# One kernel, one change: where the small vector steps of a head-attention loop stand among its block maxima

## The chip, the cores and the metric

The kernel runs on one core of a Trainium2 chip. The metric is the device time of the whole program in microseconds (us); lower is better. The engines named below are TensorE (PE in the profile, with PEld for its weight loads), VectorE (DVE), ScalarE (ACT), GpSimd (POOL) and SyncE (SP), which issues the DMAs here. The engines run their own instruction streams and meet at semaphores only.

## The reference

Two transformer layers on x of 32 sequences, 100 tokens, 256 features, with a context of 32 x 1444 x 256. Layer 0 has cross attention with a top-54 clip and a mixture of experts; layer 1 has quantised cross attention with 16 heads of 16 features over the 1444 context rows, and a float8 feed-forward. The change lies in layer 1's attention alone:

```
q = _w8a8_linear(x, wq, bq).reshape(B, N, H, D).transpose(0, 2, 1, 3)
k = (cond @ wk.T + bk).reshape(B, L, H, D).transpose(0, 2, 1, 3)
v = (cond @ wv.T + bv).reshape(B, L, H, D).transpose(0, 2, 1, 3)
scores = jnp.einsum('bhnd,bhld->bhnl', q, k) * inv_sqrt_d + mask[:, None]
attn = jax.nn.softmax(scores, axis=-1)
o = jnp.einsum('bhnl,bhld->bhnd', attn, v).transpose(0, 2, 1, 3).reshape(B, N, C)
return _w8a8_linear(o, wo, bo)          # x = x + this
```

`_w8a8_linear` divides each row by its largest magnitude over 127, rounds and clips it, multiplies by the integer weights, and scales back. The mask is all zero, so the kernel takes its branch without a mask.

## The kernel before, in words

`head_attention` works through the 32 sequences ("batches") one after the other, in a software pipeline. While batch b has its scores, exponentials and weighted sums computed, the *front* of batch b + 1 (its largest score of each row and head) and the keys and values of batch b + 2 and b + 1 are made beside it. A batch has 24 *units*: 2 halves of 8 heads by 12 chunks of the context (11 of 128 rows, one of 36). In each unit PE does 8 score matmuls into one of two PSUM buffers `hs` (L1385), ACT takes their exponentials (L1507, `exps`), and on every even unit PE multiplies the exponentials of the two units before with the values into `hacc` (L1401, called *weighted sums* here, written x32 in the timeline).

Between these, each unit has a list of *side slots* in the table `SIDES` (L1164 on), one PSUM bank each, taken in turn from a ring of three banks `front` (`RING = 3`). A slot may be filled by PE only when whoever read the bank three slots earlier has freed it, and PE works in order, so a late reader on another engine holds up all that PE has behind it. The kinds of slot:

- `max`: 48 of them, 2 in each unit: the scores of one head against one block of 512, 512 or 420 context rows (L1349), read by DVE, which writes the block's maximum (L1579).
- `keys`: 6 of them: one matmul group of the keys (L1332). ACT copies the bank with a bias (L1486, `k_rest`), ACT and POOL then split the result into three bf16 parts (L1488, L1556, L1559, L1561), and SP stacks these by DMA for the next batch.
- `values`: 6 of them, from unit 15 on (L1337), copied by ACT (L1492).
- `rows`: PE transposes the negated maxima `max_parts` (L1362), ACT copies them into the stacked queries (L1496). `rows 0` is for the first 8 heads, `rows 1` and `rows 2` for the others.
- `out`: three slots that finish the batch before: `out 0` transposes the weighted sums (L1366, which waits for ACT's copy `hoT` of them, L1511); DVE then divides and quantises in nine steps (`weigh`, L1602 to L1623), one of them behind each of the following block maxima; `out 1` transposes the integers (L1370) and ACT copies them (L1499); `out 2` multiplies with the output weights (L1375), and DVE scales, adds the bias and adds the residual (`residual`, L1627, L1630, L1634).

DVE walks the same table in `front`. In it the chain `maxima` (L1590 to L1594) makes the negated maxima of 8 heads and splits them into three bf16 parts: five small instructions, each of which waits for the one before. It runs once behind the last maximum of unit 12 (`MAX_UNIT`), for the first half of the heads, and once behind the last unit, for the second half. All DVE work stands in one queue: what is ahead of a block maximum delays the bank that this maximum frees.

Ahead of the loop PE runs the slots of the first front alone, without scores between them; the last two batches have no keys and no values to make.

The chain class with its `put` (count) and `taken` (wait for the last count) and the functions that the change touches:

Of the kernel before, what the change touches and what calls it, by code (L numbers as in the profile page):

```python
# [1107 lines left out]
def head_attention(g, t, w, ct_dram, q_dram, x_dram, y_dram):  # L1108
# [10 lines left out]
    PAIRS = B // 2  # L1119
# [3 lines left out]
    UNITS = 2 * CHUNKS  # L1123
# [25 lines left out]
    RING = 3  # L1149
# [8 lines left out]
    MS = [(h, n) for h in range(H) for n in range(len(BLOCKS))]  # L1158
    OUT_UNITS = (0, 6, 9)
    MAX_UNIT = CHUNKS  # L1160
# [5 lines left out]
    ROWS = [(0, HH), (HH, HH + HQ), (HH + HQ, H)]  # L1166
    SIDES[2] += [("rows", 1, -1), ("rows", 2, -1)]
    for v in range(UNITS):
        end = CHUNKS if v < CHUNKS else UNITS
        left = len(maxes) - (len(MS) // 2 if v < CHUNKS else 0)  # L1170
        SIDES[v] = [maxes.pop(0) for _ in range(left // (end - v))] + SIDES[v]
    for x, v in zip(KEYS, (1, 3, 5, 7, 9, 11)):
        SIDES[v].insert(0, x)
    SIDES[MAX_UNIT + 2].append(("rows", 0, 0))

# [30 lines left out]
    def filled(eng, base, i):  # L1206
        eng.wait_ge(full[i % RING], base + i // RING + 1)
# [14 lines left out]
    with nc.Block() as block:  # L1222
# [344 lines left out]
        def _(dve):  # L1567
            oc, mc = Chain(dve, o_chain), Chain(dve, mx_chain)
            OLINKS, MLINKS = 8, 4
            WEIGH = 9  # L1570
            oh = o[:].rearrange("s (h d) -> s h d", h=H)
# [11 lines left out]

            def maxima(b, order, f):

                mc.loop(b, f * MLINKS, 2 * MLINKS)
                for i in behind(order, "max", (f + 1) * len(MS) // 2):
                    read(dve, base_of(b), i)
                hs = slice(f * HH, (f + 1) * HH)
                mc.link(dve.tensor_reduce(nmax[:, hs], bmax[:, hs, :], AX.X, ALU.max, negate=True))  # L1590
                mc.link(dve.tensor_copy(mparts[:, hs, 0], nmax[:, hs]))
                mc.link(dve.tensor_tensor(mrest[:, hs], nmax[:, hs], mparts[:, hs, 0], ALU.subtract))
                mc.link(dve.tensor_copy(mparts[:, hs, 1], mrest[:, hs]))
                dve.tensor_tensor(mparts[:, hs, 2], mrest[:, hs], mparts[:, hs, 1], ALU.subtract).then_inc(mx_ready[f], 1)  # L1594

# [28 lines left out]

            def residual(b, i, u, base, place):
                filled(dve, base, place)
                dve.scalar_tensor_tensor(out=o[:], in0=fr[place % RING][0:S, 0:D], scalar=so[:, 0:1], in1=t["wo_row"][:],  # L1627
                                         op0=ALU.mult, op1=ALU.mult).then_inc(free[place % RING], 1)
                read(dve, base, place)
                oc.link(dve.tensor_tensor(o[:], o[:], t["bo_row"][:], ALU.add))  # L1630
                dve.wait_ge(x_in, 16 * b + 16)

                dve.wait_ge(x_stored[u], 16 * i + 16)
                dve.tensor_tensor(xo[u][:], o[:], xb[u][:], ALU.add).then_inc(x_done, 1)  # L1634

            def front(f, order, done=None):

                step = 0
                for v in range(UNITS + 1):
                    for x in SIDES[v]:  # L1640
                        if x in order:
                            slot(f, order, base_of(f), order.index(x))

                        now = 2 if x == ("out", 0, -2) else int(x[0] == "max" and 0 < step < WEIGH)
                        for _ in range(now if done else 0):
                            weigh(done[0], base_of(f), order.index(("out", 0, -2)), step)
                            step += 1
                        if done and x == ("out", 2, -2):
                            residual(*done, base_of(f), order.index(x))
                    if v in (MAX_UNIT, UNITS):  # L1650
                        maxima(f, order, v // UNITS)

# [10 lines left out]
            for u in range(2):  # L1663
                dve.sem_inc(x_stored[u], 16)
            front(0, FRONT)
            front(1, FRONT)
            front(2, FRONT, (0, 0, 0))
            with dve.Fori(1, PAIRS - 1) as i:
                for u in range(2):
                    b = i * 2 + u  # L1670
                    front(b + 1, FRONT, (b - 1, i - 1 + u, 1 - u))
            front(B - 1, LAST, (B - 3, PAIRS - 2, 1))
            for b in (B - 2, B - 1):
                steps = [FINAL.index(("out", step, b - B)) for step in range(3)]
                for step in range(WEIGH):
                    weigh(b, FINAL_BASE, steps[0], step)
                residual(b, PAIRS - 1, b % 2, FINAL_BASE, steps[2])

# [246 lines left out]
```

## Time and profile before

| what | us |
|---|---|
| median of the runs | 3417.67 |
| lowest and highest of 3 runs | 3413.49, 3421.64 |
| the profiled execution's own time | 3419.28 |
| its span in the profile | 3417.5 |
| PE busy in the span | 2946.6 (86%) |
| DVE busy | 2056.1 (60%) |
| ACT busy | 1668.5 (49%) |
| POOL busy | 585.6 (17%) |

The program runs its stages one after the other; the stage of the change is the stretch from about 1330 us to 3218 us of the span. A timeline row gives the start, the duration, the engine, the line, the operation, how many instructions are merged in the row, and in brackets the idle time of the engine just before it with what ended it. A matmul's end is modelled, and a following one can start before it; so the time between two starts says more of PE than the durations.

### The profile page before, as it was taken

The page shows a single profiled execution, that of the slowest core. Times are in us where ns is not written, and L with a number is a line of the kernel's source. Part 1 is how long each engine was busy: PE and PEld are TensorE (multiplying, and loading weights), DVE is VectorE, ACT ScalarE, POOL GpSimd, SP SyncE. Part 2 cuts the span into 40 slices and gives each one's busy share as a digit, 9 for nine tenths or more (in the row PEclk, how much of TensorE's full clock was granted, in tenths as well). Part 3 has the DMA queues.
Part 4 walks back from the last instruction along what each step waited for, and adds up shares of the span by engine and source line. Part 5 has one row for each costly group of instructions (what it writes and reads, how often), then busy time and mean ns, then how long its engine had stood idle before and what let it go on. Part 6 is the DMA issues. An engine that isn't in the chain of part 4 may idle for free. (4 is left out here: it accounts for less than half of the span.)

```text
span 3417.5 us, 79626 instructions
## 1 busy us (share of the span) xinstructions
PE 2946.6 (86%) x29357; PEld 1989.4 (58%) x29357; DVE 2056.1 (60%) x5803; ACT 1668.5 (49%) x2587; POOL 585.6 (17%) x650
## 2 busy tenths in 40 slices
PE   4798879885999995899999999999999999999537
PEld 3466556662666663566666666666666666666414
DVE  3577787863354545656565656666666666666366
ACT  2444434432243433455555555555555555555447
POOL 0000000000000002323232313232323222231000
PEclk7899989976999997999999999999999999999869
DMA  2544534511001014444444444444444444443201
GB/s 61 206 186 178 194 124 185 187 66 52 16 28 30 28 30 114 121 122 107 118 103 111 112 108 110 112 111 109 120 107 122 107 122 107 122 107 88 65 21 37
DMA packets 116607, 354.73 MB, mean 104 GB/s; under 512 B 11916, under 2 KB 43544, under 8 KB 108184
## 3 DMA queue, kind: packets, MB, share of 16 engines
q1 hardware_dynamic: 116376, 351.20, 36.6%
q8 instruction: 200, 3.28, 0.4%
q14 instruction: 31, 0.25, 0.0%
HBM read 142.22 MB, written 66.98 MB: 61 GB/s over the span
## 5 line engine op out<-in xcount | busy, mean ns | idle before, releaser
L1579 DVE TENSOR_REDUCE block_max<-front 100x1 f32<-100x512 f32 (+1 forms) x1536 | 944.5, 653 | 685.2 <-PE front L1349 683.6
L1507 ACT ACTIVATE probs<-hs 128x800 f32<-128x800 f32 (+1 forms) x768 | 635.2, 832 | 210.2 <-PE hs L1385 207.7
L1349 PE MATMUL front<-k_stack,hq_stack 96*100 96x512 bf16 (+1 forms) x1536 | 511.9, 381 | 67.1 <-DVE block_max L1579 51.2
L1556 POOL TENSOR_TENSOR k_rest<-k_rest,k_parts 128x512 f32<-128x512 f32 (+1 forms) x192 | 215.3, 1122 | 1224.1 <-ACT k_parts L1488 1222.9
L1385 PEld LDWEIGHTS hs<-hq_stack,k_stack 99*128 99x128 bf16 x6144 | 362.6, 99 | 90.8 <-issue 5.5
L1385 PE MATMUL hs<-hq_stack,k_stack 99*128 99x100 bf16 x6144 | 405.9, 208 | 1.5 <-issue 1.0
L1337 PE MATMUL front<-wvT,hctxT 128*128 128x256 f32 x1536 | 384.2, 394 | 5.6 <-ACT k_rest L1486 2.9
L1332 PE MATMUL front<-hctxT,wkT 128*128 128x512 f32 (+1 forms) x768 | 357.0, 589 | 17.6 <-DMA hctxT<-context_turned 15.9
L1401 PE MATMUL hacc<-probs,values 128*17 128x100 f32 x12288 | 345.2, 253 | 1.7 <-ACT probs L1507 0.9
L1337 PEld LDWEIGHTS front<-wvT,hctxT 128*128 128x128 f32 x1536 | 279.2, 191 | 106.0 <-DVE block_max L1579 53.1
L1349 PEld LDWEIGHTS front<-k_stack,hq_stack 96*100 96x100 bf16 x1536 | 172.2, 125 | 251.1 <-issue 123.1
L1401 PEld LDWEIGHTS hacc<-probs,values 128*17 128x17 f32 x12288 | 251.5, 98 | 92.2 <-issue 85.8
L1492 ACT ACTIVATE values<-front 128x512 f32<-128x512 f32 x192 | 114.6, 597 | 310.7 <-PE front L1337 310.7
L1486 ACT ACTIVATE k_rest<-front,bk 128x512 f32<-128x512 f32 (+1 forms) x192 | 127.0, 661 | 209.1 <-PE front L1332 201.9
L871 PE MATMUL ey<-W,hT 128*100 128x256 f32 x1024 | 226.4, 380 | 0.0
L1561 POOL TENSOR_TENSOR k_parts<-k_rest,k_parts 128x512 bf16<-128x512 f32 (+1 forms) x192 | 212.2, 1105 | 15.4
L510 PEld LDWEIGHTS ov<-attT,ctx 128*128 128x128 f32 (+1 forms) x1536 | 193.1, 200 | 22.3 <-issue 11.5
L510 PE MATMUL ov<-attT,ctx 128*128 128x100 f32 (+1 forms) x1536 | 202.8, 289 | 1.3 <-ACT attT L579 1.3
L861 PE MATMUL up<-XNT,W 128*128 (+1 forms) x512 | 184.5, 507 | 16.9 <-ACT hT L933 10.6
L871 PEld LDWEIGHTS ey<-W,hT 128*100 128x100 f32 x1024 | 169.5, 167 | 49.7 <-issue 1.4
L1332 PEld LDWEIGHTS front<-hctxT,wkT 128*128 128x128 f32 x768 | 133.0, 193 | 106.0 <-issue 102.4
L642 DVE MAX8 candidates<-scores 100x8 f32<-100x30 f32 (+1 forms) x1536 | 143.1, 180 | 62.7 <-ACT scores L561 46.9
(267 smaller groups left out, 3264.6 us busy)
## 6 DMA issues: line engine op xcount, KB each, us to landing
k_stack<-k_parts SPq DMA_DIRECT2D x384, 361.0 KB, 6.9
context_turned<-ctxT SPq DMA_DIRECT2D x32, 1444.0 KB, 5.8
hctxT<-context_turned SPq DMA_DIRECT2D x32, 1444.0 KB, 11.2
ctx<-in_ctx_dram SPq DMA_DIRECT2D x32, 1408.0 KB
mask<-in_mask_BxSxS_ff_dram SPq DMA_DIRECT2D x32, 564.1 KB
q_stacks<-q_stackT SPq DMA_DIRECT2D x32, 300.0 KB, 2.6
hq_stack<-q_stacks SPq DMA_DIRECT2D x64, 150.0 KB, 2.2
W<-in_L_ffn_w_dram SPq DMA_DIRECT2D x4, 1024.0 KB
```

What stands on the lines that cost most here:

```text
L510: last = pe.matmul(ov[:, k * P:k * P + S], C[u][0:WIDTH[j], j, k * P:(k + 1) * P], attT[0:WIDTH[j], j, :], start=(j == 0), stop=(j == CHUN ...
L861: last = pe.matmul(up[n % UR][:, 0:GT], t["W1"][:, k, c, f * P:(f + 1) * P], t["XNT"][:, c, bass.ds(gi * GT, GT)], start=(c == 0), stop=(c ...
L871: last = pe.matmul(yp[m % YR][0:S, 0:D], hT[:, k, f, j * S:(j + 1) * S], t["W2"][:, k, f, :], start=(f == 0), stop=(f == FC - 1))
L1332: last = pe.matmul(r[:, 0:m], t["wkT"][:, kk, k * P:(k + 1) * P], CT[1 - u if ahead else u][:, kk, c:c + m], start=(kk == 0), stop=(kk == ...
L1337: last = pe.matmul(r[:, (j % 2) * D:(j % 2 + 1) * D], CT[1 - u if ahead else u][:, kk, j * P:(j + 1) * P], t["wvT"][:, kk, :], start=(kk = ...
L1349: last = pe.matmul(r[0:S, 0:m], QS[u][0:STACK, h, :], KS[u][0:STACK, h, c:c + m], start=True, stop=not masked)
L1385: last = pe.matmul(dst, KSF[u][:, c:c + P], QS[u][:, f * HH + h, :], start=True, stop=not masked)
L1401: last = pe.matmul(acc[z:z + VW, (a // 4) * S:(a // 4 + 1) * S], V[u][:, j, a, :], pr[v % PRS][:, h // HQ, (h % HQ) * S:(h % HQ + 1) * S], ...
L1507: act.activation(pr[v % PRS][0:WIDTH[j], :, :], sc[v % 2][0:WIDTH[j], :, 0:HQ * S], ACT.Exp).then_inc(e_done, 1)
L1556: pool.tensor_tensor(rest, rest, kparts[:, 0, k, c:c + z], ALU.subtract).then_inc(mid_done, 1)
L1561: pool.tensor_tensor(kparts[:, 2, k, c:c + z], rest, kparts[:, 1, k, c:c + z], ALU.subtract).then_inc(split_done, 1)
L1579: dve.tensor_reduce(bmax[:, h, n:n + 1], r[0:S, 0:BLOCKS[n][1]], AX.X, ALU.max).then_inc(free[i % RING], 1)
```

## The change

Four things move; no arithmetic is added or taken away.

1. The five steps of `maxima` no longer run in one piece. Each stands behind one block maximum: for the first half of the heads behind maxima 24 to 28 (units 12 to 14), for the second half behind maxima 0 to 4 of the next front (units 0 to 2).
2. The three steps of `residual` are spread likewise: the first behind slot `out 2`, the other two behind the next two block maxima (22 and 23, unit 11).
3. The keys go from units 1, 3, 5, 7, 9, 11 to units 3, 5, 7, 9, 11, 13; the `rows` from unit 2 to unit 6 (second half) and from unit 14 to unit 16 (first half).
4. The `out` slots go from units 0, 6, 9 to units 2, 8, 10.

```
-    OUT_UNITS = (0, 6, 9)
+    OUT_UNITS = (2, 8, 10)
-    SIDES[2] += [("rows", 1, -1), ("rows", 2, -1)]
+    SIDES[6] += [("rows", 1, -1), ("rows", 2, -1)]
-    for x, v in zip(KEYS, (1, 3, 5, 7, 9, 11)):
+    for x, v in zip(KEYS, (3, 5, 7, 9, 11, 13)):
         SIDES[v].insert(0, x)
-    SIDES[MAX_UNIT + 2].append(("rows", 0, 0))
+    SIDES[MAX_UNIT + 4].append(("rows", 0, 0))
...
+            def maxima(b, order, f, step):
                 hs = slice(f * HH, (f + 1) * HH)
-                mc.link(dve.tensor_reduce(nmax[:, hs], bmax[:, hs, :], AX.X, ALU.max, negate=True))
-                mc.link(dve.tensor_copy(mparts[:, hs, 0], nmax[:, hs]))
...
+                if step == 0:
+                    mc.loop(b, f * MLINKS, 2 * MLINKS)
+                    for i in behind(order, "max", (f + 1) * len(MS) // 2):
+                        read(dve, base_of(b), i)
+                    mc.put(dve.tensor_reduce(nmax[:, hs], bmax[:, hs, :], AX.X, ALU.max, negate=True))
+                    return
+                mc.taken()
+                if step == 1:
+                    mc.put(dve.tensor_copy(mparts[:, hs, 0], nmax[:, hs]))
...
+                late, early, step, rest = 0 if behind_max else MSTEPS, MSTEPS, 0, RSTEPS
...
+                        if x[0] == "max" and late < MSTEPS:
+                            maxima(f - 1, FRONT, 1, late)
+                            late += 1
+                        elif x[0] == "max" and early < MSTEPS:
+                            maxima(f, order, 0, early)
+                            early += 1
+                        elif x[0] == "max" and done and 0 < step < WEIGH:
                             weigh(done[0], base_of(f), order.index(("out", 0, -2)), step)
                             step += 1
+                        elif x[0] == "max" and rest < RSTEPS:
+                            residual(*done, base_of(f), order.index(("out", 2, -2)), rest)
+                            rest += 1
...
-                    if v in (MAX_UNIT, UNITS):
-                        maxima(f, order, v // UNITS)
+                    if v == MAX_UNIT - 1:
+                        early = 0
```

On DVE, from `out 2` to the maxima of the first half (`block_max` is one block maximum, `ho` and `hx_out` the residual, `neg_max` to `max_parts` the negated maxima), before:

```order
L1579 TENSOR_REDUCE block_max<-front 100x1 x11
L1627 SCALAR_TENSOR_TENSOR ho<-front,ho_step,wo_row 100x256
L1630 TENSOR_TENSOR ho<-ho,bo_row 100x256
L1634 TENSOR_TENSOR hx_out<-ho,hx 100x256
L1579 TENSOR_REDUCE block_max<-front 100x1 x6
L1590 TENSOR_REDUCE neg_max<-block_max 100x8
L1591 CAST max_parts<-neg_max 100x8
L1592 TENSOR_TENSOR max_rest<-neg_max,max_parts 100x8
L1593 CAST max_parts<-max_rest 100x8
L1594 TENSOR_TENSOR max_parts<-max_rest,max_parts 100x8
```

The same place after the change:

```order
L1635 SCALAR_TENSOR_TENSOR ho<-front,ho_step,wo_row 100x256
L1579 TENSOR_REDUCE block_max<-front 100x1
L1639 TENSOR_TENSOR ho<-ho,bo_row 100x256
L1579 TENSOR_REDUCE block_max<-front 100x1
L1645 TENSOR_TENSOR hx_out<-ho,hx 100x256
L1579 TENSOR_REDUCE block_max<-front 100x1
L1591 TENSOR_REDUCE neg_max<-block_max 100x8
L1579 TENSOR_REDUCE block_max<-front 100x1
L1595 CAST max_parts<-neg_max 100x8
L1579 TENSOR_REDUCE block_max<-front 100x1
L1597 TENSOR_TENSOR max_rest<-neg_max,max_parts 100x8
```

One block maximum now stands between any two of these steps; the last two steps (L1599, L1601) follow in the same manner.

On PE, the first three units of a batch, from its first scores (`hs`) on (L1349 are the block scores, L1332 the keys, L1401 the weighted sums, L1366 `out 0`, L1362 the `rows`), before:

```order
L1385 MATMUL hs<-hq_stack,k_stack 128x100 x8
L1349 MATMUL front<-k_stack,hq_stack 100x512 x2
L1366 MATMUL front<-ident,hoT 100x128 x4
L1385 MATMUL hs<-hq_stack,k_stack 128x100 x8
L1332 MATMUL front<-hctxT,wkT 128x512 x2
L1349 MATMUL front<-k_stack,hq_stack 100x420
L1349 MATMUL front<-k_stack,hq_stack 100x512
L1385 MATMUL hs<-hq_stack,k_stack 128x100 x8
L1349 MATMUL front<-k_stack,hq_stack 100x512
L1349 MATMUL front<-k_stack,hq_stack 100x420
L1401 MATMUL hacc<-probs,values 17x100 x16
L1362 MATMUL front<-identb,max_parts 3x100 x8
```

The same three units after the change:

```order
L1385 MATMUL hs<-hq_stack,k_stack 128x100 x8
L1349 MATMUL front<-k_stack,hq_stack 100x512 x2
L1385 MATMUL hs<-hq_stack,k_stack 128x100 x8
L1349 MATMUL front<-k_stack,hq_stack 100x420
L1349 MATMUL front<-k_stack,hq_stack 100x512
L1385 MATMUL hs<-hq_stack,k_stack 128x100 x8
L1349 MATMUL front<-k_stack,hq_stack 100x512
L1349 MATMUL front<-k_stack,hq_stack 100x420
L1401 MATMUL hacc<-probs,values 17x100 x16
L1366 MATMUL front<-ident,hoT 100x128 x4
```

The keys and the `rows` have left these units, and `out 0` stands at their end.

On PE, units 6 and 7 (L1370 is `out 1`), before:

```order
L1385 MATMUL hs<-hq_stack,k_stack 128x100 x8
L1349 MATMUL front<-k_stack,hq_stack 100x512 x2
L1401 MATMUL hacc<-probs,values 17x100 x16
L1370 MATMUL front<-identb,ho_int 128x100 x2
L1385 MATMUL hs<-hq_stack,k_stack 128x100 x8
L1332 MATMUL front<-hctxT,wkT 128x512 x2
```

The same two units after the change:

```order
L1385 MATMUL hs<-hq_stack,k_stack 128x100 x8
L1349 MATMUL front<-k_stack,hq_stack 100x512 x2
L1401 MATMUL hacc<-probs,values 17x100 x16
L1362 MATMUL front<-identb,max_parts 3x100 x8
L1385 MATMUL hs<-hq_stack,k_stack 128x100 x8
L1332 MATMUL front<-hctxT,wkT 128x420 x2
```

The `rows` (L1362) stand where `out 1` stood, and keys 2 follows in place of keys 3. Counted through the ring, `rows 2` now takes the bank of maximum 12, and keys 2 the bank of maximum 13.

## Rows read from the trace of the kernel before

**Rows 1.** Windows: us, each engine busy (count), granted clock, DMA share, GB/s

```profile
1408.80:3149.90 1741.10, 1650.90 (x21594) 1105.09 (x21593) 1074.11 (x2088) 978.94 (x1409) 506.30 (x540) 0.99 0.45 111
1989.65:2047.41 57.76, 54.71 (x721) 36.52 (x720) 35.92 (x70) 32.62 (x47) 16.89 (x18) 1.00 0.46 113
```

**Rows 2.** Timeline of PE (start, duration, engine, work, idle before), unit 14: maxima 28 and 29

```profile
2020.60 0.38 PE L1349 MATMUL front<-k_stack,hq_stack 96*100 96x512 bf16 x1
2022.54 0.38 PE L1349 MATMUL front<-k_stack,hq_stack 96*100 96x420 bf16 x1 [1.56 <-DVE block_max L1579]
```

**Rows 3.** Timeline of DVE: two steps of the chain for unit 14

```profile
2020.27 0.17 DVE L1590 TENSOR_REDUCE neg_max<-block_max 100x8 f32<-100x24 f32 x1
...
2020.69 0.87 DVE L1592 TENSOR_TENSOR max_rest<-neg_max,max_parts 100x8 f32<-100x8 f32 x1
```

**Rows 4.** Timeline of POOL: two operations on keys

```profile
2000.77 1.30 POOL L1556 TENSOR_TENSOR k_rest<-k_rest,k_parts 128x512 f32<-128x512 f32 x1 [1.88 <-ACT k_parts L1488]
...
2020.56 0.98 POOL L1561 TENSOR_TENSOR k_parts<-k_rest,k_parts 128x420 bf16<-128x420 f32 x1
```

**Rows 5.** Timeline of PE: a batch's first three units, and unit 3's scores

```profile
2047.41 0.53 PE L1385 MATMUL hs<-hq_stack,k_stack 99*128 99x100 bf16 x8
2047.78 0.59 PE L1349 MATMUL front<-k_stack,hq_stack 96*100 96x512 bf16 x2
2048.75 0.61 PE L1366 MATMUL front<-ident,hoT 128*100 128x128 f32 x4 [0.38 <-ACT hoT L1511]
2049.20 0.53 PE L1385 MATMUL hs<-hq_stack,k_stack 99*128 99x100 bf16 x8
2049.56 1.94 PE L1332 MATMUL front<-hctxT,wkT 128*128 128x512 f32 x4
2051.34 0.56 PE L1349 MATMUL front<-k_stack,hq_stack 96*100 96x420 bf16 x2
2051.74 0.53 PE L1385 MATMUL hs<-hq_stack,k_stack 99*128 99x100 bf16 x8
2052.46 0.60 PE L1349 MATMUL front<-k_stack,hq_stack 96*100 96x512 bf16 x2 [0.19 <-ACT k_rest L1486]
2052.99 0.88 PE L1401 MATMUL hacc<-probs,values 128*17 128x100 f32 x32
2053.68 0.34 PE L1362 MATMUL front<-identb,max_parts 100*3 100x100 bf16 x4
2054.23 0.34 PE L1362 MATMUL front<-identb,max_parts 100*3 100x100 bf16 x4 [0.20 <-DVE block_max L1579]
2054.50 0.54 PE L1385 MATMUL hs<-hq_stack,k_stack 99*128 99x100 bf16 x8
```

**Rows 6.** Timeline of ACT: the copy `hoT` and the first exponentials, two batches

```profile
2048.10 0.50 ACT L1511 ACTIVATE hoT<-hacc 128x400 f32<-128x400 f32 x1
2048.49 0.84 ACT L1507 ACTIVATE probs<-hs 128x800 f32<-128x800 f32 x1
...
2105.86 0.50 ACT L1511 ACTIVATE hoT<-hacc 128x400 f32<-128x400 f32 x1
```

**Rows 7.** Timeline of DVE: the last `weigh` step, and the residual's second

```profile
2001.48 0.74 DVE L1623 TENSOR_SCALAR ho_int<-ho 100x256 bf16<-100x256 f32 x1
...
2014.38 1.19 DVE L1630 TENSOR_TENSOR ho<-ho,bo_row 100x256 f32<-100x256 f32 x1
```

**Rows 8.** Timeline of PE: maxima 18 and 19, then `out 2`

```profile
2012.24 0.60 PE L1349 MATMUL front<-k_stack,hq_stack 96*100 96x512 bf16 x2
2013.26 0.42 PE L1375 MATMUL front<-woT,ho_intT 128*100 128x256 bf16 x2 [0.42 <-ACT k_rest L1486]
```

**Rows 9.** Timeline of PE behind another batch's wait in unit 14

```profile
2543.66 0.53 PE L1349 MATMUL front<-k_stack,hq_stack 96*100 96x420 bf16 x1 [1.56 <-DVE block_max L1579]
```

**Rows 10.** Windows: the stretch behind that wait

```profile
2543.66:2546.89 3.23, 3.23 (x49) 2.68 (x50) 1.65 (x3) 0.54 (x1) 0.00 (x0) 0.51 1.04 216
```

**Rows 11.** Timeline of PE ahead of the loop: the same wait there

```profile
1386.96 0.59 PE L1349 MATMUL front<-k_stack,hq_stack 96*100 96x420 bf16 x1 [2.00 <-DVE block_max L1579]
```

More of the change, by code:

```diff
@@ L1569, in _ @@
             OLINKS, MLINKS = 8, 4
-            WEIGH = 9
+            WEIGH, MSTEPS, RSTEPS = 9, 5, 3
             oh = o[:].rearrange("s (h d) -> s h d", h=H)
@@ L1582, in slot @@
                     dve.sem_inc(free[i % RING], 1)
[L1584 to L1588, printed above, removed]
+            def maxima(b, order, f, step):
                 hs = slice(f * HH, (f + 1) * HH)
-                mc.link(dve.tensor_reduce(nmax[:, hs], bmax[:, hs, :], AX.X, ALU.max, negate=True))
-                mc.link(dve.tensor_copy(mparts[:, hs, 0], nmax[:, hs]))
-                mc.link(dve.tensor_tensor(mrest[:, hs], nmax[:, hs], mparts[:, hs, 0], ALU.subtract))
-                mc.link(dve.tensor_copy(mparts[:, hs, 1], mrest[:, hs]))
-                dve.tensor_tensor(mparts[:, hs, 2], mrest[:, hs], mparts[:, hs, 1], ALU.subtract).then_inc(mx_ready[f], 1)
+                if step == 0:
[7 more added lines that the diff above has]
+                    mc.put(dve.tensor_copy(mparts[:, hs, 0], nmax[:, hs]))
+                elif step == 2:
+                    mc.put(dve.tensor_tensor(mrest[:, hs], nmax[:, hs], mparts[:, hs, 0], ALU.subtract))
+                elif step == 3:
+                    mc.put(dve.tensor_copy(mparts[:, hs, 1], mrest[:, hs]))
+                else:
+                    dve.tensor_tensor(mparts[:, hs, 2], mrest[:, hs], mparts[:, hs, 1], ALU.subtract).then_inc(mx_ready[f], 1)
             def weigh(b, base, i, step):
@@ L1623, in weigh, with residual, front @@
                     dve.tensor_scalar(qo[:], o[:], -Q_MAX, None, ALU.max).then_inc(qo_ready, 1)
[L1625 to L1638, printed above, removed]
+            def residual(b, i, u, base, place, step):
+                if step == 0:
+                    filled(dve, base, place)
+                    dve.scalar_tensor_tensor(out=o[:], in0=fr[place % RING][0:S, 0:D], scalar=so[:, 0:1], in1=t["wo_row"][:],
+                                             op0=ALU.mult, op1=ALU.mult).then_inc(free[place % RING], 1)
+                elif step == 1:
+                    read(dve, base, place)
+                    oc.put(dve.tensor_tensor(o[:], o[:], t["bo_row"][:], ALU.add))
+                else:
+                    oc.taken()
+                    dve.wait_ge(x_in, 16 * b + 16)
+                    dve.wait_ge(x_stored[u], 16 * i + 16)
+                    dve.tensor_tensor(xo[u][:], o[:], xb[u][:], ALU.add).then_inc(x_done, 1)
+            def front(f, order, done=None, behind_max=True):
+                late, early, step, rest = 0 if behind_max else MSTEPS, MSTEPS, 0, RSTEPS
                 for v in range(UNITS + 1):
@@ L1642, in front @@
                             slot(f, order, base_of(f), order.index(x))
-                        now = 2 if x == ("out", 0, -2) else int(x[0] == "max" and 0 < step < WEIGH)
-                        for _ in range(now if done else 0):
+                        if x[0] == "max" and late < MSTEPS:
[5 more added lines that the diff above has]
+                        elif x[0] == "max" and done and 0 < step < WEIGH:
                             weigh(done[0], base_of(f), order.index(("out", 0, -2)), step)
                             step += 1
-                        if done and x == ("out", 2, -2):
-                            residual(*done, base_of(f), order.index(x))
-                    if v in (MAX_UNIT, UNITS):
-                        maxima(f, order, v // UNITS)
+                        elif x[0] == "max" and rest < RSTEPS:
+                            residual(*done, base_of(f), order.index(("out", 2, -2)), rest)
+                            rest += 1
+                        elif done and x == ("out", 0, -2):
+                            for step in range(2):
+                                weigh(done[0], base_of(f), order.index(x), step)
+                            step = 2
+                        elif done and x == ("out", 2, -2):
+                            residual(*done, base_of(f), order.index(x), 0)
+                            rest = 1
+                    if v == MAX_UNIT - 1:
+                        early = 0
             for part, value in (*((CT[u][:, :, L:LP], 0.0) for u in range(2)), *((V[u][:, RUN, :, SUMCOL:VW], 0.0) for u in range(2))):
@@ L1664, in _ @@
                 dve.sem_inc(x_stored[u], 16)
-            front(0, FRONT)
+            front(0, FRONT, None, False)
             front(1, FRONT)
@@ L1672, in _ @@
             front(B - 1, LAST, (B - 3, PAIRS - 2, 1))
+            for step in range(MSTEPS):
+                maxima(B - 1, LAST, 1, step)
             for b in (B - 2, B - 1):
@@ L1676, in _ @@
                     weigh(b, FINAL_BASE, steps[0], step)
-                residual(b, PAIRS - 1, b % 2, FINAL_BASE, steps[2])
+                for step in range(RSTEPS):
+                    residual(b, PAIRS - 1, b % 2, FINAL_BASE, steps[2], step)
 def ffn_weights(g, t, w, x_dram):
```

## The prediction

> **What bounds the kernel now.** I read the windows first. In the stage of the change, 1408.80 to 3149.90 us, PE is busy for 1650.90 of 1741.10 us, DVE for 1074.11, ACT for 978.94 and POOL for 506.30 [rows 1]. PE bounds this stage, so a gain must come out of PE's waits; DVE, with a third of its time free, matters only where it is late. One regular batch takes 57.76 us, from one ACT copy of the weighted sums to the next (2048.10 to 2105.86, [rows 6]), with PE idle for 57.76 - 54.71 = 3.05 us [rows 1]. Then I read PE's timeline through one batch and looked at the brackets. The largest wait is 1.56 us between the two maxima of unit 14, on DVE [rows 2]. DVE is in the five-step chain there: it starts at 2020.27, and one step alone takes 0.87 us [rows 3]. The next are 0.42 us at `out 2` [rows 8], 0.38 us at `out 0`, 0.20 us at `rows 2` and 0.19 us behind the first keys [rows 5]. A matmul's modelled end hides a part of each wait, so I count from start to start below: `out 0` starts 0.97 us behind two maxima, which elsewhere give way to the next work after 0.40 us (2051.34 to 2051.74), so 0.57 us is lost there rather than 0.38 [rows 5].
>
> **Prices on PE**, all from start to start in [rows 5]: eight score matmuls 0.37; two maxima 0.40; a full keys slot 1.78; `out 0` 0.45; weighted sums ahead of a transpose 0.69; the second `rows` to the next scores 0.27.
>
> **The chain at unit 14.** It goes from one piece into five, each behind a block maximum. The wait of 1.56 us goes [rows 2]. What is late next: keys 5 now stands in unit 13, and ACT's copy of it holds the bank of maximum 28, as the copy of the first keys held that of maximum 4 (0.19 us by the bracket, 0.35 by starts, [rows 5]). I take 0.16, since this block has 420 columns. The last step of the chain reads two SBUF tensors just when POOL takes up keys 5. The third step of the old chain, the same kind, took 0.87 us from 2020.69 to 2021.56, beside a POOL operation from 2020.56 to 2021.54 [rows 3, 4]; a small step that meets nothing takes 0.17 [rows 3]. So it costs between 0.17 and 0.87 us of DVE, and behind it the bank for `values 0` comes late. I take 0.25 of PE wait, since DVE is about half a block maximum ahead there. Sum: -1.56 + 0.16 + 0.25 = -1.15 us.
>
> **The batch start.** From the first scores to those of unit 3 PE took 2054.50 - 2047.41 = 7.09 us [rows 5]. Of that, 1.78 are keys and 0.82 the two `rows` (2053.68 to 2054.50); both move away, which leaves 4.49. After the change the same work is 3 x 0.37 + 3 x 0.40 + 0.69 + 0.10 (maximum to weighted sums) + 0.45 = 3.55 us without waits. The waits that I expect in it: maximum 3 now takes the bank of maximum 0 and waits 0.18 for its reader; the scores of unit 2 wait 0.24 for the first exponentials (from 2048.49, 0.84 us, [rows 6]), as these units are short now; maximum 5 waits 0.26 for DVE, which carries the late steps of the second-half chain between maxima 0 and 4. That makes 4.23. These steps cost DVE 0.1 each if they overlap and 0.17 if not [rows 3]; POOL is quiet then, as the keys have gone from these units. `out 0` no longer waits for `hoT`. Sum: 4.23 - 4.49 = -0.26 us.
>
> **Units 6 and 7.** The two `rows` now follow maxima 12 and 13, and `rows 2` takes the bank of maximum 12: 0.17 + 0.33 (wait) + 0.27 = 0.77, against 0.82 before: -0.05. The new wait is the one behind: keys 2 takes the bank of maximum 13, which DVE reads only after the last `weigh` step. That step takes 0.74 us (2001.48, [rows 7]), beside a POOL operation that runs from 2000.77 to 2002.07 [rows 4]. Maximum 12 is read 2.3 us after unit 6 starts, the step ends at 2.9, maximum 13 is read by 3.5, and PE would be ready for keys 2 at 2.9: +0.6 us. Bounds: 0.15 if the step isn't held, 1.0 if two of the steps are.
>
> The Trainium skill, SBUF — State Buffer, section "Who interferes with whom", says that a VectorE instruction with two SBUF inputs, or in a two-port mode, and a GpSimd instruction exclude each other for a whole instruction, and that the one issued first wins. The two overlapping pairs of [rows 3, 4] agree: the step ends 0.02 us after POOL's. By that rule each moved step that lands in a POOL operation costs its rest; it speaks against this change, and is the mechanism that the second rival is made of.
>
> **`out 2` and the residual.** `out 2` shared a bank with keys 4 and came 1.02 us after two maxima (2012.24 to 2013.26, [rows 8]), 0.6 more than the 0.40 they take. Now it takes the bank of maximum 19, long read. But keys 3 and keys 4 keep their copy's wait at the next maximum, 0.22: -0.38. The residual's three steps stood in one piece; the middle one took 1.19 us [rows 7]. Spread, it meets a stretch between POOL's work on keys 3 and on keys 4. I take -0.2 for PE in unit 11; bounds 0 and -0.25. The other keys have the same neighbours in the ring as before, two units later, at no cost. SP issues the key stacking of unit 12 behind the store of the residual, some 1 to 2 us later; it is needed only a half batch later, and that covers it.
>
> **Sum per batch.** -1.15 - 0.26 - 0.05 + 0.6 - 0.38 - 0.2 = -1.44; the moved chain at the batch's end and slack of some hundredths at a few slots bring it to -1.5 us. Thirty batches: -45 us.
>
> **The clock.** The thirty batches took 1741.1 us [rows 1], and 30 x 57.76 = 1732.8: 8.3 us more. In some batches PE's granted clock falls right behind the wait of unit 14: after the same 1.56 us of idle time [rows 9] it stands at 0.51 for the next 3.2 us [rows 10], the lower of its two levels, 1.2 GHz against 2.4, while an undisturbed batch has 1.00 throughout [rows 1]. With that wait gone I expect these dips to go: -8 us; bounds 0 and -8.3.
>
> **Ahead of the loop and behind it.** The same chain costs 2.00 us once [rows 11]: -2. The next-to-last batch has it too: -1.
>
> Total: -45 - 8 - 2 - 1 = -56 us against the profiled execution's 3419.28, so 3363; the median of the runs is 1.6 below that execution, which gives 3361.
>
> Bounds of this case: with neither the step of unit 6 nor the chain's last step held by POOL, a batch gains 1.5 + 0.45 + 0.25 = 2.2 us, 66 in all, with 11 more 77: 3341. With both held fully, the residual's steps held as well and the late steps at 0.17 each, a batch gains 0.5, and if the dips stay, 17 in all: 3401.
>
> **Rivals.**
> 1. *The ring only hands the wait on.* Seven places of PE's order get a new neighbour in the ring, and DVE has to read six maxima in the 4.2 us of the first three units, with seven more steps among them. If the waits there and at keys 2 add up to what unit 14 loses, a batch gains 0.2 or less: 6 us, 3412. For it: DVE waits of this length show wherever two banks come free late. Against it: DVE has 57.76 - 35.92 = 21.8 us of each batch free [rows 1], and the waits worked out above are a third of the one removed.
> 2. *Slower: POOL holds the spread steps.* Steps of the chain, the residual and `weigh` now stand each ahead of a block maximum that frees a bank. If four of them are held as the third step of the old chain was, for 0.87 - 0.17 = 0.7 us and up to 1.0 [rows 3], and PE has no slack there, a batch loses 2.8 to 4.0 and gains back the 2.2 of the bound: +0.6 to +1.8, in the middle 36 us slower with the dips staying: 3454. It decides once the held time on PE's path is over 2.2 us a batch. For it: POOL works in units 3 to 15 for 16.89 us of the batch [rows 1], a half of that stretch. Against it: of these steps the second-half chain and the first two `weigh` steps stand where POOL is idle.
> 3. *More: no step is held.* 3335 to 3345, the lower bound above.
>
> **Chances.** Forecast with its own range of 3345 to 3401: 0.75. Rival 1: 0.07. Rival 2: 0.07. Rival 3: 0.11. A measurement of this kernel can tell about 0.2% from no change, which is 6.8 us. Faster is the forecast and rival 3, 0.86, and a little of rival 1: 0.87; same 0.06; slower 0.07. For eight in ten the range runs from 3338 to 3396: it leaves out rivals 1 and 2, 0.14, and the far ends of the others.
>
> **What would show it.** In the changed profile: the bracket of 1.56 us on the block scores of unit 14 gone; batches of 56.0 to 56.5 us between two `hoT` copies; a new wait of about 0.6 us on DVE ahead of the third keys; the last `weigh` step still at 0.74, the residual's middle step down from 1.19 to about 0.42; `out 0` and `out 2` without brackets; granted clock 1.00 through the stage. I am wrong if waits on DVE or ACT above 1 us a batch appear in units 0 to 2, if small steps of the chain show 0.8 us in most batches, or if batches stay above 57 us.

## The result and the profile after

The changed kernel takes 3367.79 us in the median (3364.72 to 3369.34, 4 runs) against 3416.32 us of the kernel before: a ratio of 0.9855 with a 95% interval of 0.9838 to 0.9872, or 48.5 us less. The profiled executions lie further apart, 3364.72 against 3419.28, as that of before lies above the median of its kernel and that of after is the fastest of its four; their spans are 3362.9 and 3417.5, 54.6 us apart, and the accounts below go by these.

The view of windows for one regular batch after (us, each engine busy with its count, granted clock, DMA share, GB/s), and the ACT timeline with the copies that mark two batch ends, answer to [rows 1, 6]:

```profile
1972.51:2028.73 56.22, 55.12 (x722) 36.85 (x720) 33.34 (x70) 32.34 (x49) 17.06 (x18) 1.00 0.45 117
```

```profile
2028.73 0.50 ACT L1511 ACTIVATE hoT<-hacc 128x400 f32<-128x400 f32 x1
2084.98 0.50 ACT L1511 ACTIVATE hoT<-hacc 128x400 f32<-128x400 f32 x1
```

A batch takes 56.24 us on the mean of two neighbours, 1.52 less than 57.76, and PE's idle time in it fell from 3.05 to 1.10 us. From the first such copy (1465.89) to the thirtieth (3097.35) there are 29 batches in 1631.46 us; before, they took 1684.97 (1465.61 to 3150.58). So 53.5 of the 54.6 us lie there: 29 x 1.52 = 44.1, and the rest, 9.4, is that no batch after runs long with a fallen clock (before, eight of the 29 took 58.85 to 59.08 us at a granted clock of 0.97 over the batch, where the others have 1.00). 1.4 us lie behind it, and 0.3 us were lost ahead of it.

PE's timeline around the place of the old wait, units 13 and 14, answers to [rows 2]:

```profile
2056.75 1.64 PE L1332 MATMUL front<-hctxT,wkT 128*128 128x420 f32 x4
2058.22 0.56 PE L1349 MATMUL front<-k_stack,hq_stack 96*100 96x420 bf16 x2
2058.63 0.52 PE L1385 MATMUL hs<-hq_stack,k_stack 99*128 99x100 bf16 x8
2059.17 0.42 PE L1349 MATMUL front<-k_stack,hq_stack 96*100 96x512 bf16 x1
...
2060.33 0.38 PE L1349 MATMUL front<-k_stack,hq_stack 96*100 96x420 bf16 x1
```

Maximum 28 starts at 2059.17 and 29 at 2060.33, with no bracket on either. The weighted sums (L1401) now stand between the two, as the unit has one slot less since `rows 0` left it; before, they came behind both. The first row shows what else is new here: keys 5, 1.47 us of PE work. The batch start, which answers to [rows 5], the scores of unit 4 with the maximum behind them, and units 6 and 7:

```profile
2028.03 0.53 PE L1385 MATMUL hs<-hq_stack,k_stack 99*128 99x100 bf16 x8
...
2029.20 0.78 PE L1349 MATMUL front<-k_stack,hq_stack 96*100 96x420 bf16 x2
2030.01 0.53 PE L1385 MATMUL hs<-hq_stack,k_stack 99*128 99x100 bf16 x8
2030.38 0.81 PE L1349 MATMUL front<-k_stack,hq_stack 96*100 96x512 bf16 x2
2031.13 0.88 PE L1401 MATMUL hacc<-probs,values 128*17 128x100 f32 x32
2031.94 0.64 PE L1366 MATMUL front<-ident,hoT 128*100 128x128 f32 x4
2032.42 0.53 PE L1385 MATMUL hs<-hq_stack,k_stack 99*128 99x100 bf16 x8
...
2035.00 0.52 PE L1385 MATMUL hs<-hq_stack,k_stack 99*128 99x100 bf16 x8
2035.68 0.38 PE L1349 MATMUL front<-k_stack,hq_stack 96*100 96x420 bf16 x1 [0.15 <-ACT k_rest L1486]
...
2039.60 0.53 PE L1385 MATMUL hs<-hq_stack,k_stack 99*128 99x100 bf16 x8
2040.31 0.63 PE L1349 MATMUL front<-k_stack,hq_stack 96*100 96x512 bf16 x2 [0.18 <-ACT k_rest L1486]
...
2041.58 0.69 PE L1362 MATMUL front<-identb,max_parts 100*3 100x100 bf16 x8
2042.20 0.53 PE L1385 MATMUL hs<-hq_stack,k_stack 99*128 99x100 bf16 x8
2043.14 1.68 PE L1332 MATMUL front<-hctxT,wkT 128*128 128x420 f32 x4 [0.41 <-DVE block_max L1579]
```

`out 0` has lost its bracket. Keys 2 has a new one: 0.94 us from the scores to it, 0.57 more than the 0.37 that scores take. DVE's timeline after answers to [rows 3, 7]: the last `weigh` step, the residual's second and the chain's last; below it POOL's operation beside the first of them:

```profile
2041.79 0.69 DVE L1630 TENSOR_SCALAR ho_int<-ho 100x256 bf16<-100x256 f32 x1
...
2054.98 0.41 DVE L1639 TENSOR_TENSOR ho<-ho,bo_row 100x256 f32<-100x256 f32 x1
...
2060.51 0.46 DVE L1601 TENSOR_TENSOR max_parts<-max_rest,max_parts 100x8 bf16<-100x8 f32 x1
```

```profile
2041.18 1.16 POOL L1556 TENSOR_TENSOR k_rest<-k_rest,k_parts 128x512 f32<-128x512 f32 x1 [1.30 <-ACT k_parts L1488]
```

The last `weigh` step is held as forecast (it ends 0.14 us behind POOL's operation; where POOL is idle, in e4 below, it takes 0.28), the residual's middle step fell from 1.19 to 0.41, and the chain's last step is held for part of its bound.

### The profile page after: what moved, and what is told of

It reads as the page before. It is cut to its first block and busy times, and to the rows that moved or that the text cites. A ratio compares the mean times of both kernels' runs of the same rounds, so it can differ in the third digit from the quotient of the medians.

```text
span 3362.9 us, 79612 instructions
## 1 busy us (share of the span) xinstructions
PE 2943.1 (88%) x29357; PEld 1984.8 (59%) x29357; DVE 1979.6 (59%) x5803; ACT 1660.1 (49%) x2587; POOL 590.0 (18%) x650
## 5 line engine op out<-in xcount | busy, mean ns | idle before, releaser
L1579 DVE TENSOR_REDUCE block_max<-front 100x1 f32<-100x512 f32 (+1 forms) x1536 | 956.6, 652 | 722.2 <-PE front L1349 721.9
L1349 PE MATMUL front<-k_stack,hq_stack 96*100 96x512 bf16 (+1 forms) x1536 | 499.5, 379 | 23.8 <-ACT k_rest L1486 9.1
L1385 PEld LDWEIGHTS hs<-hq_stack,k_stack 99*128 99x128 bf16 x6144 | 355.5, 98 | 103.8 <-ACT probs L1507 12.1
L1332 PE MATMUL front<-hctxT,wkT 128*128 128x512 f32 (+1 forms) x768 | 357.8, 590 | 30.5 <-DMA hctxT<-context_turned 16.5
L1401 PE MATMUL hacc<-probs,values 128*17 128x100 f32 x12288 | 340.7, 251 | 1.6 <-ACT probs L1507 0.9
L1401 PEld LDWEIGHTS hacc<-probs,values 128*17 128x17 f32 x12288 | 248.2, 97 | 100.7 <-issue 94.0
L1349 PEld LDWEIGHTS front<-k_stack,hq_stack 96*100 96x100 bf16 x1536 | 171.8, 124 | 202.7 <-issue 124.2
L1332 PEld LDWEIGHTS front<-hctxT,wkT 128*128 128x128 f32 x768 | 132.4, 192 | 122.8 <-issue 102.8
```

What stands on the lines that cost most here:

```text
L1332: last = pe.matmul(r[:, 0:m], t["wkT"][:, kk, k * P:(k + 1) * P], CT[1 - u if ahead else u][:, kk, c:c + m], start=(kk == 0), stop=(kk == ...
L1349: last = pe.matmul(r[0:S, 0:m], QS[u][0:STACK, h, :], KS[u][0:STACK, h, c:c + m], start=True, stop=not masked)
L1385: last = pe.matmul(dst, KSF[u][:, c:c + P], QS[u][:, f * HH + h, :], start=True, stop=not masked)
L1401: last = pe.matmul(acc[z:z + VW, (a // 4) * S:(a // 4 + 1) * S], V[u][:, j, a, :], pr[v % PRS][:, h // HQ, (h % HQ) * S:(h % HQ + 1) * S], ...
L1579: dve.tensor_reduce(bmax[:, h, n:n + 1], r[0:S, 0:BLOCKS[n][1]], AX.X, ALU.max).then_inc(free[i % RING], 1)
```

## The experiments

Twelve kernels ran. The table gives each one's batch in its profiled execution (between copies `hoT`, mean of two neighbours where they alternate) and the median of its runs less that of the kernel before, measured on the same chip in the same session. The kernels ran in groups on different chips (e1 to e3 and e9; e4 to e7; e10 to e13), so two kernels of different groups are best compared by their batches.

| kernel | batch, us | time less before, us | ratio, 95% interval |
|---|---|---|---|
| before | 57.76 | | |
| changed kernel | 56.24 | -48.5 | 0.9838 to 0.9872 |
| e1: spread alone | 58.05 | +0.2 | 0.9991 to 1.001 |
| e2: table alone | 56.09 | -58.0 | 0.9818 to 0.9851 |
| e3: chain of unit 12 whole | 56.50 | -45.6 | 0.9848 to 0.9881 |
| e4: last `weigh` step later | 55.67 | -71.9 | 0.978 to 0.9816 |
| e5: second-half chain whole | 56.08 | -56.0 | 0.982 to 0.9848 |
| e6: residual whole | 56.24 | -52.2 | 0.9833 to 0.986 |
| e7: weighted sums first | 56.28 | -50.5 | 0.9836 to 0.9863 |
| e9: before, longer chain | 58.13 | +13.9 | 1.0027 to 1.0055 |
| e10: changed, keys back | 57.22 | -29.6 | 0.9902 to 0.9932 |
| e11: table, last step later | 55.50 | -77.0 | 0.9758 to 0.9785 |
| e12: keys moved alone | 56.87 | -33.7 | 0.9884 to 0.9914 |
| e13: keys 5 moved alone | 57.16 | -32.9 | 0.9886 to 0.9917 |

The theory behind the prediction (A) was that the wait of unit 14 goes because the chain is cut in five; the rival (B) that it goes because the keys slot of unit 13 now lies on PE while DVE is in the chain. e1, e2 and e3 tell these apart.

**e1.** The changed kernel, with the old table:

```
-    OUT_UNITS = (2, 8, 10)
+    OUT_UNITS = (0, 6, 9)
-    SIDES[6] += [("rows", 1, -1), ("rows", 2, -1)]
+    SIDES[2] += [("rows", 1, -1), ("rows", 2, -1)]
-    for x, v in zip(KEYS, (3, 5, 7, 9, 11, 13)):
+    for x, v in zip(KEYS, (1, 3, 5, 7, 9, 11)):
-    SIDES[MAX_UNIT + 4].append(("rows", 0, 0))
+    SIDES[MAX_UNIT + 2].append(("rows", 0, 0))
```

> The changed kernel with the old table: keys at units 1 to 11, rows at 2 and 14, outputs at 0, 6, 9, so only the spreading of the chain and of the residual is left. Theory A (spreading is what removes the 1.56 us wait of unit 14): the wait goes, the clock dips go, and 40 to 55 us of the gain are here; a batch takes 56.3 to 56.7 us. Theory B (the keys slot that now stands in unit 13 gives PE 1.5 us of work under the chain, and spreading adds nothing): a good part of the gain is missing, because the late steps of the second half meet keys 0 and the rows in units 0 to 2; 10 to 30 us faster than before.

It gained nothing: neither 40 us nor 10. In the trace the wait on block maxima in unit 14 is gone indeed, and with it the long batches, but both `rows` slots wait instead, and a batch takes 0.29 us more. PE's timeline of e1:

```profile
2002.89 0.51 PE L1362 MATMUL front<-identb,max_parts 100*3 100x100 bf16 x8 [0.95 <-DVE max_parts L1601]
...
2029.67 0.51 PE L1362 MATMUL front<-identb,max_parts 100*3 100x100 bf16 x8 [0.82 <-DVE max_parts L1601]
```

and DVE's, the step that the first of them waits for:

```profile
2001.65 1.09 DVE L1601 TENSOR_TENSOR max_parts<-max_rest,max_parts 100x8 bf16<-100x8 f32 x1
```

That step stands beside a POOL operation (from 2001.56, 1.16 us). Spread over five block maxima the chain ends later, and the `rows` are what needs its end. So with the `rows` where they were, spreading turns one wait into two.

**e2.** The kernel before, with the new table (the reverse of the diff above).

> The kernel before with the new table alone: chain and residual stay in one piece. Theory A: the wait of 1.56 us in unit 14 stays, the dips stay, the moved slots are worth 0 to 9 us (0 to 0.3 us a batch); within 10 us of before. Theory B: keys 5 in unit 13 covers the chain of 1.6 us; the wait shrinks to 0.8 us or less, and 25 us or more of the gain are here.

Theory A falls as the reason of the gain: with chain and residual in one piece the batch takes 56.09 us, 0.15 less than with them spread. PE's timeline of e2 in units 13 and 14, then DVE's below the same stretch:

```profile
2054.63 1.64 PE L1332 MATMUL front<-hctxT,wkT 128*128 128x420 f32 x4
2056.10 0.56 PE L1349 MATMUL front<-k_stack,hq_stack 96*100 96x420 bf16 x2
...
2057.05 0.42 PE L1349 MATMUL front<-k_stack,hq_stack 96*100 96x512 bf16 x1
...
2058.21 0.38 PE L1349 MATMUL front<-k_stack,hq_stack 96*100 96x420 bf16 x1
```

```profile
2055.07 0.17 DVE L1590 TENSOR_REDUCE neg_max<-block_max 100x8 f32<-100x24 f32 x1
2055.28 0.41 DVE L1591 CAST max_parts<-neg_max 100x8 bf16<-100x8 f32 x1
2055.72 0.17 DVE L1592 TENSOR_TENSOR max_rest<-neg_max,max_parts 100x8 f32<-100x8 f32 x1
2055.92 1.03 DVE L1593 CAST max_parts<-max_rest 100x8 bf16<-100x8 f32 x1
2056.98 0.17 DVE L1594 TENSOR_TENSOR max_parts<-max_rest,max_parts 100x8 bf16<-100x8 f32 x1
```

The chain takes 2.08 us (2055.07 to 2057.15), longer than the 1.71 of before (2020.27 to 2021.98), and PE has no bracket: from 2054.63 it is at keys 5 for 1.47 us, then at the weighted sums between the two maxima, and by the time it comes to maximum 29 the bank is free. How much keys 5 does alone, e12 and e13 show.

**e3.** The changed kernel, its first-half chain whole:

```
-                    if v == MAX_UNIT - 1:
-                        early = 0
+                    if v == MAX_UNIT:
+                        for early in range(MSTEPS):
+                            maxima(f, order, 0, early)
+                        early = MSTEPS
```

> The changed kernel with the first-half chain alone back in one piece behind unit 12. Theory A: about 1.5 us a batch come back with the dips, 40 to 50 us slower than the changed kernel, near 3410. Theory B: keys 5 in unit 13 covers it; 0 to 24 us slower than the changed kernel (0 to 0.8 us a batch, from maxima 31 and values 0 that come late), few or no dips.

0.26 us a batch more than the changed kernel, and no batch with a fallen clock: theory B, and the whole worth of spreading this half, with all else as in the changed kernel, is that 0.26. With the residual whole as well it is gone: e2 and e5 (below), both with the second half whole, differ by this half and the residual alone, whole in e2 and spread in e5, and take 56.09 and 56.08 us.

**e9.** The kernel before, its first step of the first-half chain six times:

```
...
-                mc.link(dve.tensor_reduce(nmax[:, hs], bmax[:, hs, :], AX.X, ALU.max, negate=True))
+                for _ in range(1 if f else 6):
+                    mc.link(dve.tensor_reduce(nmax[:, hs], bmax[:, hs, :], AX.X, ALU.max, negate=True))
```

> The kernel before with the first step of the first-half chain run six times instead of once (same result), which lengthens the chain by about 5 x 0.2 = 1.0 us. Each batch is 1.0 us longer, 30 us. If the fall of the granted clock follows from the length of the wait, it comes in far more than one batch in five: up to 30 x 1.24 - 8 = 29 us on top, 50 to 60 us slower. If it has to do with something else, the dips stay as many and the kernel is 28 to 33 us slower.

Neither: 13.9 us. PE's timeline, and DVE's below:

```profile
2021.10 0.38 PE L1349 MATMUL front<-k_stack,hq_stack 96*100 96x420 bf16 x1 [1.92 <-DVE block_max L1579]
```

```profile
2018.47 1.23 DVE L1591 TENSOR_REDUCE neg_max<-block_max 100x8 f32<-100x24 f32 x6
...
2019.95 0.17 DVE L1593 TENSOR_TENSOR max_rest<-neg_max,max_parts 100x8 f32<-100x8 f32 x1
```

The first step took 1.06 us longer, as meant, but the third came 0.70 us cheaper than the 0.87 of [rows 3]: it now starts behind POOL's operation, which ends at 2019.75. The wait grew by 0.36 only, and a batch by 0.37. The 29 batches took 7.7 us more than 29 x 58.13, against 9.9 more than 29 x 57.76 before, so a longer wait brought no more falls of the clock.

**e10.** The changed kernel with the keys back at 1, 3, 5, 7, 9, 11.

> The changed kernel with the keys alone back at units 1 to 11; chain and residual stay spread, rows and outputs stay moved, so that the rows no longer wait for the chain's last step as they do with the old table. If spreading alone also removes the wait of unit 14 once the rows stand later (two cures for one wait), this runs 30 to 55 us faster than before. If the keys slot in unit 13 is the only cure, the wait comes back in another place in units 12 to 15 and it is within 15 us of before.

29.6 us faster than before, just short of the first expectation. Of PE's waits, and below them the DVE step that the second goes back to,

```profile
2049.19 0.34 PE L1362 MATMUL front<-identb,max_parts 100*3 100x100 bf16 x4 [0.96 <-DVE block_max L1579]
...
2064.53 0.42 PE L1349 MATMUL front<-k_stack,hq_stack 96*100 96x512 bf16 x1 [0.59 <-DVE block_max L1579]
```

```profile
2062.74 1.13 DVE L1645 TENSOR_TENSOR hx_out<-ho,hx 100x256 f32<-100x256 f32 x1
```

neither belongs to the chain. The first is `rows 2` in unit 6, for which maximum 12 is read late, behind a `weigh` step of 1.07 us beside POOL's work on keys 2. The second is in unit 13, in the slot that takes the bank of maximum 24; DVE reads that maximum behind the residual's last step, 1.13 us here and 0.42 in the changed kernel. Unit 14 has no bracket, and `values 0` behind it starts 0.90 us after its pair of maxima instead of 0.61. So the spread chain leaves some 0.3 us of the 1.56 without keys 5: spreading is a second cure for this wait. What it is worth in time is open, since `rows` and outputs are moved in e10 too, which puts the weighted sums between maxima 28 and 29, and no run has them moved with the chain whole and keys 5 at unit 11.

**e12, e13.** The kernel before with all keys two units later, and with keys 5 alone at unit 13:

```
-    for x, v in zip(KEYS, (1, 3, 5, 7, 9, 11)):
+    for x, v in zip(KEYS, (3, 5, 7, 9, 11, 13)):     # e12
+    for x, v in zip(KEYS, (1, 3, 5, 7, 9, 13)):      # e13
```

> The kernel before with the keys alone at units 3 to 13; rows, outputs, chain and residual as before. If the keys slot under the chain is what pays, 40 to 60 us faster than before and no wait above 0.6 us in unit 14. Rival: rows and outputs are needed too, as out 0 and the rows now stand in units without keys: 10 to 30 us.

> The kernel before with one slot moved, keys 5 from unit 11 to unit 13. The chain at unit 12 is then covered and its 1.56 us wait goes; but unit 11 is left bare behind the residual's 2.4 us in one piece, and PE should wait there, 1 us or more, in its place: within 20 us of before. Rival: DVE catches up in units 10 to 12, and 40 us or more are gained by this one slot.

One entry of the table, e13, gives 32.9 us, between both expectations. PE's timeline of e13,

```profile
2061.77 0.38 PE L1349 MATMUL front<-k_stack,hq_stack 96*100 96x420 bf16 x1 [0.94 <-DVE block_max L1579]
...
2064.15 1.64 PE L1332 MATMUL front<-hctxT,wkT 128*128 128x420 f32 x4
2065.62 0.56 PE L1349 MATMUL front<-k_stack,hq_stack 96*100 96x420 bf16 x2
```

and of e12, maximum 29:

```profile
2065.07 0.38 PE L1349 MATMUL front<-k_stack,hq_stack 96*100 96x420 bf16 x1 [0.24 <-DVE block_max L1579]
```

In e13 unit 14 has no wait on DVE, but unit 11, left bare behind the residual, has one of 0.94. The weighted sums stand behind both maxima there, as before, so they are not needed for it; but moving keys 5 also took POOL's work on it away from the chain, which takes 1.00 us here (1.71 before). e12 comes to 33.7 us, between its expectations as well: its keys 4 covers the residual, while `out 0` and `out 2` keep their old waits (0.37 and 0.42), and `rows 2` waits 0.51 for 0.20. Its chain takes 2.07 us, as long as e2's, and 0.24 us of wait stays in unit 14; in e2 the weighted sums stand between the maxima and can cover it, though no run tests that alone. The table as a whole takes those waits away too: 58.0 in e2.

**e4.** The changed kernel, the last `weigh` step two block maxima later:

```
...
+                        elif x[0] == "max" and done and step == WEIGH - 1 and hold:
+                            hold -= 1
                         elif x[0] == "max" and done and 0 < step < WEIGH:
```

> The changed kernel with the last of the nine weigh steps two block maxima later, behind maximum 14, so that maximum 13 is read before it. If the wait of keys 2 (0.57 us from start to start in the changed kernel) is due to that step, it goes: 12 to 17 us faster than the changed kernel. Rival: the bank is late anyway or the wait moves to the next keys: within 4 us of it.

55.67 us, 0.57 less, which is the wait itself (in time, 19.7 us less than e6 of the same group, which has the changed kernel's batch; 12 to 17 were expected). PE's timeline of e4:

```profile
2035.51 0.54 PE L1385 MATMUL hs<-hq_stack,k_stack 99*128 99x100 bf16 x8
2035.89 1.64 PE L1332 MATMUL front<-hctxT,wkT 128*128 128x420 f32 x4
```

From the scores to keys 2 it is 0.38 us now, and no bracket.

**e5, e6.** The changed kernel with the second-half chain whole behind the last unit, and with the residual whole behind `out 2`:

```
...
+                for late in range(MSTEPS):              # e5, behind the loop over the units
+                    maxima(f, order, 1, late)
...
-                            residual(*done, base_of(f), order.index(x), 0)      # e6
-                            rest = 1
+                            for rest in range(RSTEPS):
+                                residual(*done, base_of(f), order.index(x), rest)
...
```

> The changed kernel with the second-half chain back in one piece behind the last unit. DVE is idle there, and maximum 5 needs no longer wait: 0.2 us a batch, 4 to 8 us faster than the changed kernel. Rival: units 0 to 2 are paced by ACT's exponentials, and spreading this half costs nothing: within 3 us.

> The changed kernel with the residual back in one piece behind out 2 in unit 10. By the prediction's price 0.2 us a batch come back: 6 us slower than the changed kernel. Rival: keys 4 follows at once, DVE is idle for 1.9 us under it, and the residual's steps fit in: within 3 us, even if the middle step is held by POOL at 1.2 us.

e5: 56.08, so spreading this half costs 0.16 us a batch, as expected. In time it is 3.8 us apart from e6, a kernel with the changed kernel's batch, and their intervals overlap. e6: 56.24, no difference; keys 4 covers the residual, whole or spread.

**e7.** The changed kernel with another order on PE:

```
+    SUMS_FIRST = (4, 8, 10, 12, 14)
...
-                        if n == (len(mine) + 1) // 2:
+                        if n == (0 if v in SUMS_FIRST and len(mine) > 1 else (len(mine) + 1) // 2):
                             weigh(b, u, v, prev)
```

> The changed kernel with PE's weighted sums ahead of the block maxima in units 4, 8, 10, 12 and 14, so that ACT has 0.8 us more for the copy of the keys' bank that the next maximum takes. If that copy is what these units wait for (0.31, 0.17, 0.22, 0.25 and 0.17 us from start to start), 1.1 us a batch go: 25 to 33 us faster than the changed kernel. Rival: the two maxima, now later, come late to the reader of the next slot, and the wait only moves: within 8 us.

56.28 us: the waits only moved. Maxima behind the weighted sums no longer wait for ACT's copy, but the next slots wait for DVE. PE's timeline of e7:

```profile
2050.07 0.53 PE L1386 MATMUL hs<-hq_stack,k_stack 99*128 99x100 bf16 x8
2050.75 1.99 PE L1333 MATMUL front<-hctxT,wkT 128*128 128x512 f32 x4
...
2064.52 0.42 PE L1350 MATMUL front<-k_stack,hq_stack 96*100 96x512 bf16 x1 [0.54 <-DVE block_max L1580]
```

Keys 3 starts 0.68 us behind the scores instead of 0.37, and a new wait of 0.54 us stands in unit 15. In time it is 1.7 us from e6, inside the rival's 8.

**e11.** e2 with the edit of e4.

> The kernel before with the new table (chain and residual in one piece) and the last weigh step two block maxima later. The two gains stand in different units, so they should add: 56.09 - 0.57 = 55.5 us a batch, 73 to 78 us faster than before, near 3343, faster than the changed kernel by 20 to 27 us. Rival: the late step stands where the one-piece work needs DVE and the sum is 10 us or more short.

The gains add: 55.50 us a batch, 3340.97 us, 77.0 less than before. It is the fastest of all, with none of the spreading, the new table, and one `weigh` step later.

## Why the prediction came out as it did

- **The time.** Forecast 3361, range 3338 to 3396, measured 3367.79; -1.5 us a batch forecast, -1.52 in the trace. That the sum per batch came out so near is in part luck: from unit 14 on a batch gained 0.37 us more than forecast, and ahead of it 0.37 less.
- **The chain at unit 14: the wait went, but the step that I named is not needed for it.** "It goes from one piece into five ... The wait of 1.56 us goes" is the step that failed, as the reason of the gain. e2 and e3 keep the chain whole and the wait stays away; e1 spreads it, has no such wait either, and gains nothing, as the `rows` wait in its place. The time goes with the table, above all with keys 5 in unit 13, which alone gives 32.9 us (e13). I had that slot in hand ("keys 5 now stands in unit 13") and asked only what it makes late, not what it covers.
- **Its worth was set too low.** The 0.25 us that I charged to `values 0` didn't come: from the pair of maxima to `values 0` it takes 0.61 us after, and 0.60 before. The chain's last step was held for 0.3 us (0.46 against 0.16 to 0.17 in quiet), and DVE had that much in hand. The stretch from unit 14's scores to the batch's end went from 27.18 to 25.66 us (2020.23 to 2047.41 before, 2058.63 to 2084.29 after): -1.52 instead of -1.15.
- **The rest of the batch gained nothing**, where I had -0.35 with the slack: from the batch's first scores to those of unit 14 it is 30.58 us before and 30.60 after. The batch start took 4.39 us, not 4.23. The largest miss is ACT's copy of keys 0: its wait of 0.35 us stood inside the 4.49 of before, left the batch start with keys 0, and came back in unit 4 as 0.31 us (2035.00 to 2035.68, less 0.37), where I wrote "at no cost". The same wait for keys 1 went from 0.21 us in unit 4 to 0.34 in unit 6. Against these, the `rows` took 0.62 us (2041.58 to 2042.20), not 0.77.
- **Keys 2: right**, 0.57 us for 0.6, with e4 as its proof. The working misread one thing on the way: [rows 3, 4] hold one overlapping pair, not two, the one that ends 0.02 us behind POOL; the last `weigh` step of [rows 7] ended 0.15 us behind the operation of [rows 4] (2002.22 against 2002.07).
- **`out 2` and the residual: the wait went, and again the reason was beside it.** The residual's -0.2 is there whether it is spread or not (e6).
- **The clock: right in effect.** Eight of the 29 batches before ran over 57.76 us, with the clock fallen behind the 1.56 us wait [rows 9, 10]; after, none does (29 x 56.24 = 1630.96 of 1631.46): 9.4 us for the 8 forecast. Kernels with a wait of 1.56 or 1.92 us have such batches, e1, e10, e12 and e13, with none above 0.96, have not. That a longer wait would bring more of them, e9 didn't show.
- **Ahead of the loop: mis-sized.** I expected -2. From the first block scores to the first batch the stretch went from 50.53 to 49.97 us (1358.30 to 1408.83, 1360.38 to 1410.35). In PE's timeline after, keys 0 waits behind six maxima, and most of the 2.00 us [rows 11] came back as the two waits below it, behind steps of the spread chain that took 0.93 us (L1597) and 0.65 (L1599):

```profile
1363.84 3.53 PE L1332 MATMUL front<-hctxT,wkT 128*128 128x512 f32 x4 [0.81 <-DVE block_max L1579]
...
1389.10 0.42 PE L1349 MATMUL front<-k_stack,hq_stack 96*100 96x512 bf16 x1 [1.01 <-DVE block_max L1579]
1390.25 0.42 PE L1349 MATMUL front<-k_stack,hq_stack 96*100 96x512 bf16 x1 [0.74 <-DVE block_max L1579]
```

- **The next-to-last batch** went from 35.55 to 34.10 us, where I had -1.
- **Rival 2** (POOL holds the spread steps) names a thing that does happen: 1.09 us in e1, 1.07 and 1.13 in e10. In the changed kernel's regular batches the only such step that PE waits for is the `weigh` step.

## What to carry to other kernels

When a wait goes together with two edits, one of which cuts the late work and one of which lays other work over it, price each alone: here the cover did the job, and the cut was worth 0.26 us a batch at one place, next to another cut, and cost 0.16 at another. The table without any cut is the faster kernel (56.09 against 56.24). In a ring of three banks it is worth asking of every slot what stands three slots ahead and what its reader does just before. And a chain cut in pieces ends later, so look at who waits for its end.

## What the runs showed of the hardware

Small casts on DVE can be held by POOL as two-input operations are. In e2 one cast of 100 x 8 values took 1.03 us and another 0.41, against 0.17 to 0.18 in quiet; e3 shows 1.02 and 0.51, the first of them beside a POOL operation that began 0.19 us earlier and ended 0.03 us before it:

```profile
2062.02 1.02 DVE L1599 CAST max_parts<-max_rest 100x8 bf16<-100x8 f32 x1
```

```profile
2061.83 1.18 POOL L1561 TENSOR_TENSOR k_parts<-k_rest,k_parts 128x512 bf16<-128x512 f32 x1
```

The Trainium skill, SBUF — State Buffer, section "Who interferes with whom", counts `copy` and `cast` among the operations that can take the port pair shared with GpSimd, where the operands meet the conditions for it, the later one waiting for the whole of the earlier; these rows agree, for a cast of 8 columns. I had bounded two-input steps by it and priced the casts at 0.1. And lengthening a chain can make a later step cheaper, as in e9, when it starts it behind the holder.
